# Adding ten biases on TensorE instead of at the exits from PSUM, in a four-stage graph network

## The diff under test

The ten biases (of V and of the output in L1 and L3, of hl, hs and hr in both layers of L2) are loaded on two partitions each, scaled and split into fp16 halves: the first partition holds the high half, the second the low half. A matmul whose stationary operand is one on these two partitions and zero elsewhere opens the accumulation of each graph in the projection and writes the bias into every row. The exits of hl, hs and hr are then plain ScalarE copies; V's high half is copied out of PSUM by ScalarE and its low half is subtracted out of PSUM by VectorE; the steps `V.out`, `hr0.bias`, `hr1.bias` and `xb` are gone. The transposed context of the attention (`t_hi`, `t_lo`) and L2's `expu` have tiles of their own. `WALK` and `PLACES` are new throughout.

```diff
@@ -52,6 +52,9 @@
 FIRST_WEIGHT = {"mL0": 0, "mR0": 1, "H0": 2, "mL1": 3, "mR1": 4, "H1": 5}
 
 
+BIASES = ("L1_bv", "L1_bo", "L2_bl0", "L2_bs0", "L2_br0", "L2_bl1", "L2_bs1", "L2_br1", "L3_bv", "L3_bo")
+
+
...
@@ -69,10 +72,10 @@
 
 
 PLACES = {
-    0: "L2.S1 L2.hr1 L1.S0 L1.V L1.S2 L1.P0 L0.T0 L0.mR1 L0.H1 L0.C1 L2.hr0 L2.X0 L1.Q",
-    1: "L2.hl1 L3.Y L1.S1 L0.mR0 L0.U0 L3.K L1.Y L3.S1 L3.S0 L2.S0 L2.hl0 L2.C0 L2.T0",
-    2: "L3.P1 L2.X1 L2.hs1 L0.mL0 L0.H0 L3.V L0.U1 L3.S2 L3.P0",
-    3: "L2.C1 L1.S3 L0.C0 L3.Q L1.P1 L0.mL1 L3.S3 L2.hs0 L1.K",
+    0: "L2.C0 L1.Q L2.S1 L2.hr1 L2.C1 L0.mL0 L0.U0 L0.T0 L0.mL1 L0.H1 L0.C1 L2.hr0 L2.X0",
+    1: "L3.P1 L3.Y L1.S1 L1.V L0.C0 L3.K L3.V",
+    2: "L3.P0 L1.K L2.hs1 L0.mR0 L0.H0 L3.Q L0.mR1 L3.S1 L3.S3 L2.hs0",
+    3: "L2.T0 L2.hl1 L2.X1 L1.S0 L1.S3 L1.S2 L1.P0 L1.P1 L1.Y L0.U1 L3.S0 L2.S0 L2.hl0 L3.S2",
 }
 PLACE = {tuple(name.split(".")): n for n, names in PLACES.items() for name in names.split()}
...
@@ -80,10 +83,10 @@
 LAST_READ = {
     "L0": {"mL0": "V mL0.lo", "mR0": "V mR0.lo", "U0": "V U0.mask", "H0": "S H0.out", "C0": "V C0.ctx",
            "T0": "S T0.relu", "mL1": "V mL1.lo", "mR1": "V mR1.lo", "U1": "V U1.mask", "H1": "S H1.out", "C1": "V C1.ctx"},
-    "L2": {"S0": "S S0.exp", "X0": "V X0.mask", "hl0": "V hl0.out", "hr0": "S hr0.out", "hs0": "V hs0.out",
-           "C0": "V C0.ctx", "T0": "S T0.relu", "S1": "S S1.exp", "X1": "V X1.mask", "hl1": "V hl1.out",
-           "hr1": "S hr1.out", "hs1": "V hs1.out", "C1": "V C1.ctx"},
-    "L1": {"Q": "V Q.lo", "K": "V K.lo", "V": "V V.out", "S0": "V S0.add", "S1": "V S1.add",
+    "L2": {"S0": "S S0.exp", "X0": "V X0.mask", "hl0": "S hl0.out", "hr0": "S hr0.out", "hs0": "S hs0.out",
+           "C0": "V C0.ctx", "T0": "S T0.relu", "S1": "S S1.exp", "X1": "V X1.mask", "hl1": "S hl1.out",
+           "hr1": "S hr1.out", "hs1": "S hs1.out", "C1": "V C1.ctx"},
+    "L1": {"Q": "V Q.lo", "K": "V K.lo", "V": "V V.lo", "S0": "V S0.add", "S1": "V S1.add",
            "S2": "V S2.add", "P0": "V P0.out", "S3": "V S3.add",
            "P1": "V P1.out", "Y": "V Y.res"},
...
@@ -92,30 +95,30 @@
 
 
 WALK = """
...
+    -L0:masks ---L2:C0 ----L3:V.lo ----L3:S2.add ----L3:S2.max ---L2:C0.ctx ----L3:S2.exp ---L2:C0.stats ----L3:P0
+    ----L3:X2.hi -L0:load ----L3:X3.dhi --L1:Q ----L3:X3.lo ---L2:C0.root ---L2:C0.shift ---L2:C0.norm ----L3:X2.lo
+    --L1:Q.hi ---L2:T0 ----L3:P0.out ---L2:T0.relu ----L3:X2.dhi ---L2:T0.hi --L1:Q.lo ----L3:X3.dlo ----L3:X2.dlo
...
@@ -242,9 +245,12 @@
 
         w_hi = sb("w_hi", [P, len(WEIGHTS), C, D], F16)
         w_lo = sb("w_lo", [P, len(WEIGHTS), C, D], F16)
-        rows = {n: sb(f"row_{n}", [P, D]) for n in (
-            "L0_b0", "L0_b1", "L0_a", "L0_c", "L1_bv", "L1_bo", "L2_bl0", "L2_bs0", "L2_br0",
-            "L2_bl1", "L2_bs1", "L2_br1", "L2_a", "L2_c", "L3_bv", "L3_bo")}
+        rows = {n: sb(f"row_{n}", [P, D]) for n in ("L0_b0", "L0_b1", "L0_a", "L0_c", "L2_a", "L2_c")}
+
+
+        bias_rows = sb("bias_rows", [P, 3, D], F16)
+        bias_ones = sb("bias_ones", [P, 4, P], F16)
+        first_rows = sb("first_rows", [P, 2])
         cols = {n: sb(f"col_{n}", [P, C]) for n in ("L0_a", "L0_c", "L2_a", "L2_c")}
         ident = sb("ident", [P, P])
...
@@ -288,8 +294,7 @@
         m_hi, m_lo = ([m_all[:, 2 * s + n, :].rearrange("p (c t) -> p c t", c=C) for s in range(2)] for n in range(2))
         h_r = sb("h_r", [P, 2, D])
         h_s = sb("h_s", [P, 2, D])
-
-        G["L2"]["expu"] = h_s[:, :, 0:P]
+        G["L2"]["expu"] = sb("expu", [P, 2, P])
 
 
         G["L0"]["t32"] = m_all[:, 0:2, :].rearrange("p s f -> p (s f)").bitcast(F32)\
@@ -320,7 +325,11 @@
 
         probs_lo = [both_halves(sc[:, c].rearrange("p h n -> p (h n)"))[:, 0:HB * P] for c in range(2)]
         rows_lo = both_halves(row_a[:, :, :].rearrange("p g d -> p (g d)"))[:, 0:2 * D]
-        t_hi, t_lo = (p[:, 0:2 * C, :].rearrange("p (g c) n -> p g c n", g=2) for p in (pt_hi, pt_lo))
+        t_hi, t_lo = (sb(f"t_{half}", [P, 2, C, P], F16) for half in ("hi", "lo"))
+
+        bias_f32 = qk_rows[:, :, :, :].rearrange("p g h n -> p (g h n)").bitcast(F32)[:, 0:3 * D]
+        bias_hi = pt_hi[:, :, :].rearrange("p h n -> p (h n)")[:, 0:3 * D]
+        bias_all = bias_rows[:, :, :].rearrange("p s d -> p (s d)")
 
 
...
@@ -515,6 +524,12 @@
                         load_weight(n + 3)
                     if n == 2:
                         load_params(L0_ROWS, L0_COLS, l0_params_loaded)
+                    if n == 3:
+                        sp.wait_ge(ones_ready, 3)
+                        for m, name in enumerate(BIASES):
+                            q = 32 * (m % 4)
+                            sp.dma_start(bias_f32[q:q + 2, m // 4 * D:(m // 4 + 1) * D],
+                                         vectors[name].unsqueeze(0).to_broadcast([2, D])).then_inc(bias_loaded, 16)
                     if n + 4 == len(WEIGHTS):
                         load_params([n for n in rows if n not in L0_ROWS], [n for n in cols if n not in L0_COLS],
...
@@ -581,7 +596,7 @@
                 elif part in ("dhi", "dlo") and job != "T":
 
                     c = int(job[-1]) % 2
-                    reader = {"X0": "Y", "X1": "P1", "X2": "P0", "X3": "P0"}[job]
+                    reader = {"X0": "P1", "X1": "P1", "X2": "P0", "X3": "P0"}[job]
                     other, pair = last_before(kind, f"{job}.{part}", turn, reader)
                     free = through((other, reader, pair))
                     if free[1]:
@@ -596,11 +611,21 @@
                 elif (job, part) == ("T", "dhi"):
 
                     sp.wait_ge(a_hi[kind].sem, a_hi[kind].at(kind, "T", turn))
-                    sp.dma_start_transpose(pt_hi[:, 0:2 * C, :], probs_hi[:, 0, :]).then_inc(hi_moved[0].sem, 16)
+                    other, pair = last_before(kind, "T.dhi", turn, "Y")
+                    free = through((other, "Y", pair))
+                    if free[1]:
+                        sp.wait_ge(*free)
+                    sp.dma_start_transpose(t_hi[:, :, :, :].rearrange("p g c n -> p (g c) n"), probs_hi[:, 0, :])\
+                      .then_inc(hi_moved[0].sem, 16)
                 elif (job, part) == ("T", "dlo"):
 
                     sp.wait_ge(a_lo[kind].sem, a_lo[kind].at(kind, "T", turn))
-                    sp.dma_start_transpose(pt_lo[:, 0:2 * C, :], rows_lo).then_inc(rows_moved.sem, 16)
+                    other, pair = last_before(kind, "T.dlo", turn, "Y")
+                    free = through((other, "Y", pair))
+                    if free[1]:
+                        sp.wait_ge(*free)
+                    sp.dma_start_transpose(t_lo[:, :, :, :].rearrange("p g c n -> p (g c) n"), rows_lo)\
+                      .then_inc(rows_moved.sem, 16)
                 elif (kind, job) == ("L3", "store"):
 
...
@@ -615,12 +640,13 @@
 
         @block.tensor
         def _(pe):
-            def split_products(tile, stationary, moving, last):
+            def split_products(tile, stationary, moving, last, opens=True):
 
                 (a_hi_, a_lo_), (b_hi_, b_lo_) = stationary, moving
                 for k in range(C):
                     for n, (a, b) in enumerate(((a_hi_, b_hi_), (a_hi_, b_lo_), (a_lo_, b_hi_))):
-                        mm = pe.matmul(tile, a(k), b(k), start=(k == 0 and n == 0), stop=(k == C - 1 and n == 2))
+                        mm = pe.matmul(tile, a(k), b(k), start=(opens and k == 0 and n == 0),
+                                       stop=(k == C - 1 and n == 2))
                 if last is not None:
 
                     mm.then_inc(last, 1)
@@ -636,15 +662,22 @@
                                    [lambda k, m=m: m[:, w, k, cols_] for m in (w_hi, w_lo)],
                                    [lambda k, h=h: h[:, :, k, :] for h in ht], full if o == C - 1 else None)
 
-            def row_projection(tile, weight, ht, full, turn):
+            def row_projection(tile, weight, ht, full, turn, bias=None):
 
                 w = WEIGHTS.index(weight)
                 if not turn.from_on(1):
                     pe.wait_ge(weight_split, w + 1)
+                    if bias is not None:
+                        pe.wait_ge(bias_ready, 1)
                 for g in range(2):
+                    if bias is not None:
+                        m = BIASES.index(bias)
+                        pe.matmul(tile[:, g * 512:g * 512 + D], bias_ones[:, m % 4, :], bias_rows[:, m // 4, :],
+                                  start=True, stop=False)
                     split_products(tile[:, g * 512:g * 512 + D],
                                    [lambda k, h=h: h[:, g, k, :] for h in ht],
-                                   [lambda k, m=m: m[:, w, k, :] for m in (w_hi, w_lo)], full if g else None)
+                                   [lambda k, m=m: m[:, w, k, :] for m in (w_hi, w_lo)], full if g else None,
+                                   opens=bias is None)
 
             def transpose_rows(tile, source, full):
...
@@ -691,7 +724,7 @@
```

(136 more changed lines are left out.)

6 lines of the change are left out of this document (3 added, 3 removed).

## What the kernel has to compute

```python
def L0(h, adj):                 # two layers
    for l in range(2):
        u = gate(h @ (h @ W_left[l].T).T, h @ (h @ W_right[l].T).T, adj) / sqrt(384)
        e = exp(u) * adj
        h = relu(layer_norm((e / e.sum(2)) @ (h @ W_lin[l].T + b_lin[l]), ln_a[l], ln_b[l]))
    return h

def attention(x, adj, scale_adj):   # L1 (2 * adj) and L3 (1 * adj), 12 heads of 32
    q, k = x @ Wq.T, x @ Wk.T
    v = x @ Wv.T + bv
    p = softmax(q @ k.T * scale + scale_adj * adj)   # per head
    return (p @ v) @ Wo.T + bo

def L2(h, adj):                 # two layers
    for l in range(2):
        a = softmax(h @ h.T / sqrt(384)) * adj
        attn = a / (a.sum(-1) + 1e-10)
        hl, hs, hr = h @ Wl[l].T + bl[l], h @ Ws[l].T + bs[l], h @ Wr[l].T + br[l]
        ctx = (attn * upper) @ hl + diag(attn)[:, None] * hs + (attn * lower) @ hr
        h = relu(layer_norm(ctx) * g[l] + beta[l])
    return h

for f in (L0, L1, L2, L3):
    x = layernorm(x + f(x, adj))
```

## Baseline

| | |
|---|---|
| time, median of 3 runs | 3347.27 us (3345.02 to 3347.36) |
| profiled execution | 3344.71 us, span 3342.9 us |
| PE, TensorE's matmuls | 2755.1 us busy, 82%, 23552 instructions |
| PEld, TensorE's weight loads | 1873.7 us, 56% |
| DVE, VectorE | 2642.6 us, 79%, 5527 instructions |
| ACT, ScalarE | 1750.5 us, 52%, 3797 instructions |
| POOL, GpSimd | 809.2 us, 24%, 654 instructions |
| chain that ended last, by engine | PE 34%, DVE 29%, issue 17%, DMA 8%, POOL 5%, ACT 5% |

### Profiler output for the unedited kernel

One profiled execution on the slowest core, in us unless ns is written; L12 is line 12 of the kernel. 1 busy time (PEld: TensorE's weight loads), 2 busy tenths in 40 slices (PEclk: granted clock), 3 DMA queues, 4 the chain that ended last, 5 costly groups with the idle time before them and its releaser, 6 DMA issues.

```text
span 3342.9 us, 61915 instructions
## 1 busy us (share of the span) xinstructions
PE 2755.1 (82%) x23552; PEld 1873.7 (56%) x23552; DVE 2642.6 (79%) x5527; ACT 1750.5 (52%) x3797; POOL 809.2 (24%) x654
## 2 busy tenths in 40 slices
...
GB/s 197 60 84 97 103 105 103 100 113 100 105 108 100 103 100 114 94 104 109 99 108 101 110 98 104 105 103 103 110 106 98 109 99 104 101 113 101 90 74 57
DMA packets 1182119, 341.99 MB, mean 102 GB/s; under 512 B 1114752, under 2 KB 1181824, under 8 KB 1181824
## 3 DMA queue, kind: packets, MB, share of 16 engines
...
## 4 chain that ended last, share of the span: by engine, by line
PE 34%; DVE 29%; issue 17%; DMA 8%; POOL 5%; ACT 5%; DVEq 2%; SPq 0%; ACTq 0%; POOLq 0%
PE ps L623 29%; DMA stack_q<-qk_rows 5%; POOL L_small L1372 4%; DVE sc L1243 4%; DVE L_neg_max L1229 2%; DVE L_h_l L1079 2%; DVE L_h_l L1114 2%; DVE m_all L1024 2%; DVE L_h_l L1099 2%; DVEq L988 2%; DVE L_small L985 2%; DVE L_h_l L1141 2%; ACT qk_rows L865 2%; DVE sc L1251 2%; PE ps L653 2%
## 5 line engine op out<-in xcount | busy, mean ns | idle before, releaser
L623 PE MATMUL ps<-w_hi,L_ht 128*128 128x384 f16 x3072 | 809.2, 335 | 79.7 <-DVE sc L1243 60.1
L623 PE MATMUL ps<-w_hi,a_ht 128*128 128x384 f16 x2304 | 618.4, 341 | 80.1 <-DMA a_ht<-qk_rows 43.7
L939 ACT ACTIVATE sc<-sc,L_neg_max 128x128 f32<-128x128 f32 x1536 | 474.5, 388 | 324.4 <-DVE L_neg_max L1229 324.4
L623 PE MATMUL ps<-w_lo,L_ht 128*128 128x384 f16 x1536 | 514.8, 335 | 0.0
L1372 POOL TENSOR_TENSOR L_small<-L_small,neg_half 128x2 f32<-128x2 f32 x192 | 201.9, 1051 | 1159.3 <-DVE L_small L1093 558.7
L623 PEld LDWEIGHTS ps<-w_hi,L_ht 128*128 128x128 f16 x3072 | 308.3, 100 | 296.5 <-DVE sc L1243 67.2
L623 PE MATMUL ps<-L_ht,w_hi 128*128 128x256 f16 x2304 | 388.2, 276 | 27.4 <-DMA L_ht<-m_all 14.8
L623 PE MATMUL ps<-w_lo,a_ht 128*128 128x384 f16 x1152 | 393.1, 341 | 0.0
L623 PEld LDWEIGHTS ps<-w_hi,a_ht 128*128 128x128 f16 x2304 | 234.6, 102 | 244.3 <-issue 67.4
L623 PE MATMUL ps<-L_ht,w_lo 128*128 128x256 f16 x1152 | 317.4, 275 | 0.0
L865 ACT ACTIVATE qk_rows<-ps 128x384 f16<-128x384 f32 x512 | 208.7, 492 | 188.6 <-DMA stack_q<-qk_rows 135.1
...
## 6 DMA issues: line engine op xcount, KB each, us to landing
...
```

The lines of the kernel that those rows point to most:

```text
L623: mm = pe.matmul(tile, a(k), b(k), start=(k == 0 and n == 0), stop=(k == C - 1 and n == 2))
L939: e = act.activation(sc[:, b % 2, h, :], sc[:, b % 2, h, :], ACT.Exp, bias=neg_max[kind][:, b, h:h + 1])
```

## Measured

New time over old: 0.9752, so faster.

The kernel after took 3263.44 us (median of 4 runs, 3260.64 to 3271.77) against 3347.32 us for the kernel before in the same sessions. The ratio is 0.9752, with a 95% interval of 0.973 to 0.9774: 2.5% faster, 83.9 us.

What follows compares the result with a forecast made beforehand. No engine was taken as full (TensorE busy 871, VectorE 830 of 1000 us), so the gain had to come from fewer TensorE waits: 1.0 us per pair times 32, plus some 5 us at the ends, gives 3310 us, range 3230 to 3390.

Steps and rivals of the forecast that it cites:

- what the bias matmuls add to TensorE's time: TensorE, projections: 20 added matmuls of 384 columns per pair, 0.163 us each, add 3.3 us per pair, 104 us over 32 pairs.
- TensorE's idle time: TensorE's short waits for tiles that VectorE and ScalarE fill or free: to fall from 12.4 to about 8 us per pair.
- The turn before: Period of one pair of graphs in the kernel before: 96.4 us, with TensorE busy about 84.0 and idle 12.4.
- The turn after: Period of one pair of graphs in the kernel after: to fall to about 95.4 us, 1.0 us less for each of 32.
- VectorE's relief: VectorE: six bias evictions of about 0.95 us go, four V-split pieces of 0.55 us come: 3.5 us less per pair, 112 in all.
- GpSimd's adds: GpSimd: the hr bias add (1.76 us in the chain) and output bias add go, so two exits become one step shorter.
- The ends: Start and end of the run, where one pair crosses the walk in slightly fewer steps: some 5 us gained.
- The rival: Bias matmuls stand behind their projections' waits; idle stays 12.4 us, the added 3.3 per pair come whole: about 3450 us; slower 0.28.

## Review

### Why the prediction was right in direction and range and wrong in size

The kernel after took 3263.4 us, 83.9 us or 2.5% less than the kernel before, where 3310 us, 37 us less, was forecast as the likeliest time, in a range of 3230 to 3390 us.

**The step that failed: what the bias matmuls add to TensorE's time.** The sum set a fall of TensorE's idle time, 4.4 us per pair or 141 us over 32 pairs, against the whole price of the added matmuls, 640 of 0.163 us, 104 us. Over the whole run the idle time (span less busy time) fell by 145 us, from 587.8 to 443.1, but the busy time rose by only 61 us, from 2755.1 to 2815.9. So 43 of the 47 us that the forecast missed lie in this one term: 3.3 us per pair were put down, and from 1000 to 3000 us the busy time rose by 1.7. The forecast left out TensorE's clock, though the granted clock of 0.97 stood in its rows. In that window TensorE ran at 1.2 GHz for 5.7 us per pair before and 2.8 us after, and its matmuls of 384 columns follow one another every 0.32 us there and every 0.162 us at 2.4 GHz. By an estimate from these numbers the 2.9 us less at half speed give back about 1.4 of the 3.3 us; the rest of the difference is open. In the old order with the new exits (biases by matmul, ScalarE copies, V split out of PSUM) and with plain DMA copies for the transposes, leaving the bias matmuls out saved 41.1 us of time, and the granted clock from 1000 to 3000 us was 0.98 without them and 0.99 with them.

**The turn before: misread, with little effect.** The sum began with one pair of graphs per 96.4 us, read from one block of matmuls that came back in the chain of waits. That was one of the shortest turns: by a step that comes once per pair they last 95.1 to 100.5 us, and the mean of 31 is 98.2 us. The turn after was forecast at 95.4 us and measured at 95.4 us over 31 turns, but that is luck: it was built from the same short turn, as 84.0 us of busy time, 3.3 us of added matmuls and about 8 us of idle time. With 98.2 us the busy part is 85.5 us and the same sum gives 96.8 us, 1.4 us less per pair in place of 1.0, and a time near 3297 us. So the misread turn explains at most 13 of the 47 us.

**TensorE's idle time: right in size, in part by luck.** It was forecast to fall from 12.4 to about 8 us per pair; between 1000 and 3000 us it fell from 12.9 to 8.6 us. The fall was not worked out, the relief of VectorE on which it rested came out twice as large, and the new order, to which the forecast gave no share, made a part of it: with plain copies the idle time was 12.0 us before, 9.4 with the moved work in the old order, and 8.2 with the new order too.

**VectorE's relief: half of it was missed.** The forecast was 3.5 us less per pair, from evictions that move or shrink. The trace shows 7.5 us (81.5 to 74.0 us per pair). The rest is mostly short steps, 3.3 us per pair: on 2 and 12 elements per partition, they took 562 and 512 ns on the mean before and 180 and 171 ns after. In the kernel before one of them started 0.07 us behind GpSimd's 1.80 us add of hr's bias and ended with it, after 1.75 us; TensorE then waited 2.27 us for the eviction that stood behind it. The Trainium skill, SBUF — State Buffer, section "SBUF: two separate sides", says that a VectorE instruction with two SBUF inputs and a GpSimd instruction that reads SBUF take turns on a shared pair of ports, and the later one is blocked for the whole of the other; the trace agrees, with 1.75 us beside 1.80 us.

**GpSimd's adds: right that they counted, wrong in how.** The prediction took them for a hop on the way out of PSUM. Put back on a spare tile that nobody reads or waits for, the four adds per pair cost 105.2 us in the old order with the new exits, and the short VectorE steps were as long as before (578 and 511 ns on the mean); the waits for GpSimd's own results grew by 1 us in 2000 at the most. V's split put back on GpSimd, which is a real hop, cost 5.3 us, hardly more than the kernel before differed between the same sessions (3.1 us).

**The ends: no gain.** 5 us were expected; the time behind the last turn's marked step grew from 100.7 to 103.7 us.

**The rival did not come.** It held that TensorE's idle time stays and the matmuls come whole on the time, 3450 us. The idle time fell by 4.3 us per pair, more than the matmuls' 3.3, and of these only 1.7 came on TensorE's busy time.

**The main cause.** VectorE's queue became 7.5 us shorter per pair, so TensorE waits less, 145 us over the run, and runs less often at its half clock, so that the added matmuls take only 61 us of it back. Two parts of that were put back alone, in the old order with the new exits and with plain copies for the DMA transposes: the four hl and hs exits per pair on VectorE cost 74.5 us, GpSimd's four adds beside VectorE 105.2 us. They don't add up: the two kernels with plain copies differ by 94.1 us, of which 61.2 us come with the new exits in the old order. The new order gives the other 32.9 us on top of them; with the old exits put back into it, it was 245.8 us slower than the old order, and TensorE waited 130.6 us in 2000 for two GpSimd results for which it does not wait in the old order with the old exits. The tiles of their own for the context and `expu` were not tried apart from the new exits. Why the parts overlap so much, and how they share the gain in the new order, was not tried.
